# Edge attributes split in batches of 16 tiles, a table made inside a loop, and fewer pauses between scatters

**Profile.** The page is one execution under the profiler, slowest core; times in us unless marked ns, Lnnn a source line. Parts: engine busy times, 40 slices in busy tenths (PEclk is TensorE's granted clock), DMA queues, the critical chain, the costliest instruction groups (busy, mean ns, idle before and its releaser), DMA issues.

```text
span 6518.0 us, 89020 instructions
## 1 busy us (share of the span) xinstructions
PE 4829.3 (74%) x23849; PEld 3403.9 (52%) x23850; DVE 4743.5 (73%) x6566; ACT 2239.0 (34%) x4540; POOL 3495.3 (54%) x4276
## 2 busy tenths in 40 slices
PE   8825999983888843377774776777778999965558
PEld 4414888872776733333332665666666555851213
DVE  9796886553777869899997888888885000259897
ACT  5623444431555423355553222222205000133334
POOL 0087887777777457789995677777740000000000
PEclk9998999996999965599997888878888999958777
DMA  9983444444889579952234566666641444136674
GB/s 248 281 212 70 139 139 139 139 133 151 282 281 305 200 250 323 301 159 87 71 104 152 198 217 215 218 218 219 219 116 47 146 153 150 35 88 198 183 209 134
DMA packets 724465, 1161.53 MB, mean 178 GB/s; under 512 B 275824, under 2 KB 491353, under 8 KB 710204
## 3 DMA queue, kind: packets, MB, share of 16 engines
q1 hardware_dynamic: 362610, 558.94, 29.7%
q0 software_dynamic: 128608, 306.51, 14.8%
q10 hardware_dynamic: 232938, 292.36, 13.2%
HBM read 672.52 MB, written 484.93 MB: 178 GB/s over the span
## 4 chain that ended last, share of the span: by engine, by line
DVE 30%; PE 29%; POOL 19%; issue 11%; DMA 6%; ACTq 2%; ACT 1%; SPq 1%; DVEq 0%; POOLq 0%
POOL slots_by_block_pair L941 13%; PE psall L1680 8%; PE psall L1532 8%; DVE arena L2218 7%; DVE arena L2227 6%; DVE arena L2192 6%; DMA arena<-table_x,arena 4%; POOL arena L983 4%; PE psall L1613 4%; DVE arena L2281 3%; DVE arena L2424 3%; POOL idle L943 2%; ACTq L1129 1%; DMA arena<-counts 1%; PE psall L1397 1%
## 5 line engine op out<-in xcount | busy, mean ns | idle before, releaser
L972 POOL DMA_INDIRECT slots_by_src<-arena,pos_s x806 | 1335.6, 1657 | 251.0 <-POOL idle L974 177.3
L983 POOL DMA_INDIRECT arena<-table_x,arena x856 | 954.9, 1116 | 359.2 <-issue 240.6
L941 POOL DMA_INDIRECT slots_by_block_pair<-arena x806 | 833.8, 1034 | 562.4 <-DVE arena L1994 314.5
L1590 PE MATMUL psall<-arena 128*65 128x312 f32 (+3 forms) x3000 | 895.1, 435 | 257.6 <-DVE arena L2227 257.5
L1613 PE MATMUL psall<-arena 128*125 128x256 f32 x1712 | 583.3, 514 | 339.0 <-DVE arena L2281 339.0
L1140 ACT ACTIVATE arena<-psall 128x250 f32<-128x250 f32 (+2 forms) x1002 | 327.4, 368 | 1442.9 <-PE psall L1625 1041.1
L1532 PE MATMUL psall<-arena 128*128 128x250 f32 x2880 | 650.1, 381 | 211.6 <-DVE arena L2172 116.0
L1590 PEld LDWEIGHTS psall<-arena 128*65 128x65 f32 (+1 forms) x3000 | 348.0, 129 | 804.0 <-DVE arena L2227 488.6
L1505 PE MATMUL psall<-shared_w,arena 128*128 128x256 f32 x3264 | 750.5, 383 | 0.0
L1532 PEld LDWEIGHTS psall<-arena 128*128 128x128 f32 x2880 | 537.8, 191 | 324.4 <-issue 265.5
L1613 PEld LDWEIGHTS psall<-arena 128*125 128x125 f32 x1712 | 442.8, 265 | 456.4 <-DVE arena L2281 358.9
(11 more groups left out here) (327 smaller groups left out, 7464.2 us busy)
## 6 DMA issues: line engine op xcount, KB each, us to landing
arena<-counts SPq DMA_DIRECT2D x375, 312.5 KB, 3.3
arena<-slots_by_src SPq DMA_DIRECT2D x107, 1040.0 KB, 4.7
filters<-arena ACTq DMA_DIRECT2D x204, 520.0 KB
arena<-filters POOLq DMA_DIRECT2D x160, 520.0 KB
slots_by_src<-shared_on SPq DMA_DIRECT2D x8, 9230.0 KB, 76.7
weights_out<-arena ACTq DMA_DIRECT2D x125, 320.0 KB, 3.0
counts<-arena ACTq DMA_DIRECT2D x125, 312.5 KB
weights_in<-arena ACTq DMA_DIRECT2D x125, 312.5 KB
```

What stands on the lines that cost most here:

```text
L941: G.indirect_dma_start(slots_c, bass.IndirectOffsetOnAxis(ap=pos_c[:, j, q:q + 1], axis=0), rec_c[:, c, :], None).then_inc(s["scattered_c" ...
L972: G.indirect_dma_start(slots_s, bass.IndirectOffsetOnAxis(ap=pos_s[:, c:c + 1], axis=0), ring_s[:, g % SLOTS, c % TG, :], None).then_inc(r ...
L983: G.indirect_dma_start(hg[:, f % 2, j, :], None, t_x1, bass.IndirectOffsetOnAxis(ap=pay_s[:, f % 2, j, S_IDX:S_IDX + 1].bitcast(I32), axis ...
L1590: last = MM(ps[gat_bank(n, wn, h_, c)][0:F + 1, 0:z - a], rows, g["e1"][:, q % g["RE"], a:z], start=(b == 0), stop=(b == NT - 1))
```

**Old kernel.**

| what | value |
|---|---|
| runs | 6536.09, 6536.39, 6540.7 us |
| median | 6536.39 us |
| span of the profiled execution, first to last instruction | 6518.0 us |
| its own whole time | not listed apart; its span is 18.4 us under the median |
| mean granted TensorE clock | 0.875 of full |
| busy share | PE 74%, DVE 73%, POOL 54%, ACT 34% |
| first scatter, first to last instruction | 326.2 to 1546.7 us |
| filter loop on PE | 591 to 1449 us |

**Task.**

```python
# layer 0: attention over edges, 4 heads
e   = leaky_relu(a_src[src] + a_dst[dst], 0.2)
out = segment_sum(h[src] * softmax_by_dst(e), dst)
# layer 1: a filter for every edge, worked out from its 20 attributes
filt = silu(rbf @ Wf1 + bf1) @ Wf2 + bf2
agg  = segment_sum(x[col] * filt, row)
# layer 2: weighted sums in both directions, then a gate
a_in, a_out = segment_sum(feat_in[src] * iw, dst), segment_sum(feat_out[dst] * ow, src)
# layer 3: two attention layers of one head, and a small MLP
```

**Change tried.** Four things are edited. (1) The attributes are loaded and split 16 tiles at a time, in two halves of a buffer; of the four DVE steps for a batch one is done in each turn of the loop, a batch ahead. The first two loads, and the split of the first batch, are issued ahead of the first layer norm. (2) PE takes its tile of `apart` at an address worked out in a register. (3) The tile table is made in the filter loop, in 14 parts, from turn 107 on; SP stores it after the last attribute load. (4) In both scatters the pause stands after every four (in the first scatter the last ten pauses stand after three), and its memset has 256 columns.

```diff
-        idle = sb("idle", [LANES, 64])
+        idle = sb("idle", [LANES, 256])
...
+            sp.wait_ge(s["cleared"], 1)
+            def attr_load(it):
+                if it >= 2:
+                    sp.wait_ge(s["f_step"], 4 * (it - 2) + 2)
+                c0 = GE_C * it
+                n = min(GE_C, EC - c0)
...
+                to = attr[:, it % 2, :, 0:RB]
+                sp.dma_start(to[0:112, 0:n], av[0:112, c0:c0 + n, :]).then_inc(atl[it % 2], 16)
+                sp.dma_start(to[112:127, 0:n], av[112:127, c0:c0 + n, :]).then_inc(atl[it % 2], 16)
+                sp.dma_start(to[127:128, 0:last_n], a_last[:, last0:last0 + last_n, :]).then_inc(atl[it % 2], 16)
+            for it in range(2):
+                attr_load(it)
             sp.wait_ge(s["att_ready"], 1)
...
             sp.dma_start(ends_b, d_ends.rearrange("s d -> (s d)").partition_broadcast(LANES)).then_inc(s["ends_in"], 16)
+            for it in range(2, FILTERS):
+                attr_load(it)
             sp.wait_ge(s["tab_made"], 1)
...
-            skewed(sp, EP // GE_C, SLOTS, [(attr_load, 0)], tail=4)
...
                                              rec_c[:, c, :], None).then_inc(s["scattered_c"], 16)
-                        settle(G.memset(idle[:, :], 0.0))
+                    settle(G.memset(idle[:, :], 0.0))
...
                                          ring_s[:, g % SLOTS, c % TG, :], None).then_inc(ringed[g % SLOTS], 16)
-                    settle(G.memset(idle[:, :], 0.0))
+                settle(G.memset(idle[:, :], 0.0))
...
             def turn_attr(it, sl):
-                turn_wait(pe, s["f_step"], 4, SLOTS, it, sl)
+                pe.wait_ge(s["f_step"], 4 * it + 4)
...
+                    tile = apart[:, bass.ds((it & 1) * GE_C + TG * sl + j, 1), :, :]
                     last = MM(ps[4][0:RK, j * LANES:(j + 1) * LANES],
-                              apart[:, sl % 2, j, :, :].rearrange("p q c -> p (q c)"), idnb[:, :],
+                              tile.rearrange("p j q c -> p (j q c)"), idnb[:, :],
...
             dve.sem_inc(s["att_ready"], 1)
+            def attributes(it, part):
+                whole = attr[:, it % 2, :, :]
+                of = apart[:, GE_C * (it % 2):GE_C * (it % 2 + 1), :, :]
+                if part == 0:
+                    dve.wait_ge(atl[it % 2], 48 * (it // 2 + 1))
+                    if it >= 2:
+                        dve.wait_ge(s["f_turned"], SLOTS * (it - 1))
+                else:
+                    dve.wait_ge(s["f_step"], 4 * it + part)
+                if part == 0:
+                    ins = V.tensor_copy(of[:, :, 0:3, :], whole.unsqueeze(2).to_broadcast([LANES, GE_C, 3, RB + 1]))
+                elif part == 1:
+                    ins = V.tensor_tensor(arest, whole, of[:, :, 0, :], ALU.subtract)
+                elif part == 2:
+                    ins = V.tensor_copy(of[:, :, 3:5, :], arest.unsqueeze(2).to_broadcast([LANES, GE_C, 2, RB + 1]))
+                else:
+                    ins = V.tensor_tensor(of[:, :, 5, :], arest, of[:, :, 3, :], ALU.subtract)
+                ins.then_inc(s["f_step"], 1)
+            for part in range(4):
+                attributes(0, part)
...
             for c in range(NQ + 3):
-                if c < NQ:
-                    attributes(*divmod(c, SLOTS))
+                if c and c <= 4 * (FILTERS - 1):
+                    attributes((c - 1) // 4 + 1, (c - 1) % 4)
                 if c >= 3:
                     filter_out(*divmod(c - 3, SLOTS))
                 if c < 4 * NT:
                     sort_block(*divmod(c, 4))
                 elif c < 4 * NT + 7:
                     sort_places(c - 4 * NT)
+                elif c < 4 * NT + 21:
+                    tile_table(c - 4 * NT - 7)
```

More of the change, by code:

```diff
@@ L495, in gnn_kernel @@
         ctl = [sem(f"ct_ld{n}") for n in range(4)]
-        atl = [sem(f"attr_ld{n}") for n in range(SLOTS)]
+        atl = [sem(f"attr_ld{n}") for n in range(2)]
         fst = [sem(f"filt_st{n}") for n in range(SLOTS)]
@@ L2085, in _ @@
                 .then_inc(s["as_made"], 1)
-            dve.wait_ge(s["ends_in"], 32)
-            link(V.tensor_copy(tnum, tnum_i[:, :]))
-            for j in range(12):
-                link(V.tensor_scalar(tjunk, ends_b, tnum[:, j:j + 1], None, ALU.is_le))
-                link(V.tensor_reduce(tcol[:, 0, j:j + 1], tjunk, AX, ALU.add))
-            link(V.tensor_copy(tint, tcol[:, 0, :].rearrange("p (g j) -> p g j", j=TG)))
-            bits, more = tcol[:, 1, 0:3].bitcast(I32), tcol[:, 2, 0:3].bitcast(I32)
@@ L2095, in _ @@
-            link(V.memset(tword, 0))
-            link(V.tensor_scalar(bits, tint[:, :, TG - 1], 1.0, None, ALU.add))
-            link(V.tensor_scalar(tword[:, 0:3], bits, FREE_BIT, None, ALU.logical_shift_left))
-            for j in range(TG):
-                link(V.tensor_scalar(bits, tint[:, :, j], 7, None, ALU.bitwise_and))
-                link(V.tensor_scalar(more, bits, BANK_BIT + 3 * j, None, ALU.logical_shift_left))
-                link(V.tensor_tensor(tword[:, 0:3], tword[:, 0:3], more, ALU.bitwise_or))
@@ L2102, in _ @@
-            link(V.tensor_scalar(ends_i, ends_b[0:1, :], 1.0, None, ALU.add))
-            dve.sem_inc(s["tab_made"], 1)
-            def attributes(it, sl):
-                whole = attr[:, sl, :, :]
-                part, rest = apart[:, sl % 2, :, :, :], arest[:, sl % 2, :, :]
-                dve.wait_ge(atl[sl], 48 * (it + 1))
-                turn_wait(dve, s["f_turned"], 1, SLOTS, it, sl, back=2)
-                V.tensor_copy(part[:, :, 0:3, :], whole.unsqueeze(2).to_broadcast([LANES, TG, 3, RB + 1]))\
-                    .then_inc(s["f_step"], 1)
-                turn_wait(dve, s["f_step"], 4, SLOTS, it, sl, c=1)
-                V.tensor_tensor(rest, whole, part[:, :, 0, :], ALU.subtract).then_inc(s["f_step"], 1)
-                turn_wait(dve, s["f_step"], 4, SLOTS, it, sl, c=2)
-                V.tensor_copy(part[:, :, 3:5, :], rest.unsqueeze(2).to_broadcast([LANES, TG, 2, RB + 1]))\
-                    .then_inc(s["f_step"], 1)
-                turn_wait(dve, s["f_step"], 4, SLOTS, it, sl, c=3)
-                V.tensor_tensor(part[:, :, 5, :], rest, part[:, :, 3, :], ALU.subtract).then_inc(s["f_step"], 1)
+            bits, more = tcol[:, 1, 0:3].bitcast(I32), tcol[:, 2, 0:3].bitcast(I32)
@@ new lines, in tile_table @@
+            def tile_table(part):
+                if part == 0:
+                    dve.wait_ge(s["ends_in"], 32)
+                    link(V.tensor_copy(tnum, tnum_i[:, :]))
+                elif part <= 12:
+                    j = part - 1
+                    link(V.tensor_scalar(tjunk, ends_b, tnum[:, j:j + 1], None, ALU.is_le))
+                    link(V.tensor_reduce(tcol[:, 0, j:j + 1], tjunk, AX, ALU.add))
+                else:
+                    link(V.tensor_copy(tint, tcol[:, 0, :].rearrange("p (g j) -> p g j", j=TG)))
+                    link(V.memset(tword, 0))
+                    link(V.tensor_scalar(bits, tint[:, :, TG - 1], 1.0, None, ALU.add))
+                    link(V.tensor_scalar(tword[:, 0:3], bits, FREE_BIT, None, ALU.logical_shift_left))
+                    for j in range(TG):
+                        link(V.tensor_scalar(bits, tint[:, :, j], 7, None, ALU.bitwise_and))
+                        link(V.tensor_scalar(more, bits, BANK_BIT + 3 * j, None, ALU.logical_shift_left))
+                        link(V.tensor_tensor(tword[:, 0:3], tword[:, 0:3], more, ALU.bitwise_or))
+                    link(V.tensor_scalar(ends_i, ends_b[0:1, :], 1.0, None, ALU.add))
+                    dve.sem_inc(s["tab_made"], 1)
```

37 lines of the change are left out of this document (12 added, 25 removed).

**Estimate beforehand.** POOL's first scatter was taken as the bound, ahead of the PE-bound filter loop; 68.8 us off for the pauses less 4 for longer casts gave 65, so 6536.4 - 65 = 6471 us, range 6440 to 6505.

**After the run.** The edit saved 0.98% of the run time.

The changed kernel takes 6479.02 us (median of four, 6470.15 to 6493.06) beside 6536.24 for the kernel before on the same chip: a ratio of 0.9902, 95% interval 0.9875 to 0.993. A second set of runs, on a chip where the kernel before took 6556.73, gave 6488.81 and 0.9897 (0.9875 to 0.992). So it is faster by 1%, 57 us; the forecast was 65 off and 6471.

The account below looks back on a forecast made before the run.

Parts of the forecast that it names:

- What ends last: Before the pair counts: POOL's first scatter ends last, with 92 us to give before the filter loop takes its place.
- The gaps: First scatter: 0.30 us idle between plain scatters, 0.31 for a pause's memset; 1150.9 us against 1219.7, 68.8 shorter.
- Rival 2: First scatter: the pause was free, only the longer memset counts, 15 us more, 6551; chance 0.08 together with rival 1.
- rival 4: First scatter: each long cast holds its scatters, 16 us lost instead of 4, time 6483; chance 0.12 for 6478 to 6488.
- rival 1: Layer 0's attention: a held scatter delays SP's store, 6519 or 6574; slower 0.08 (with Rival 2), part lost 0.07 (with register work).
- the pair counts, whose length stays as it is: Stage after the first scatter: the chain still passes through POOL into it, and its length does not change.
- The longer casts: DVE's split by 16 tiles: holds scatters 0 to 0.025 us more on some 650, 0 to 16 us; 4 taken.
- scatters, as before: 833.8: First scatter: the 806 scatter instructions themselves take 833.8 us, unchanged, in the sum of 1150.9.
- Edit 1's and 3's worth on the path: Filter loop: 75 us less DVE work and a loop 29 us sooner, both worth nothing while the scatter ends later.
- rival 3: Filter loop takes over: 6415 if gaps vanish (6415 to 6455: 0.08), or 6532 if register work is twice its upper end, unhidden.
- The second scatter's pause: Second scatter, beside pair counts and masks: off the path, priced at nothing, with 27 us of cover before SP's store.
- The register work: PE's tile addresses in the filter loop: 0 us taken, hidden behind queued matrix work; at most 59 us unhidden.

Follow-up runs that it names:

- e1: The changed kernel with the old pause, a memset of 64 columns after every scatter, in both scatters: 6548.58 us, ratio 1.0019.
- e6: The kernel before, split still four tiles at a time, with no pause in the first scatter and the old one in the second: 6438.21 us.
- e2: The kernel before with the new pause alone, 256 columns behind four scatters, in both scatters: 6444.65 us.
- e7: The kernel before with the new pause alone in both scatters, run again for its own trace: 6443.64 us.
- e9: The kernel before with the tile table in the filter loop and the new pauses, split still four tiles at a time: 6455.03 us (kernel before there: 6556.73).
- e11: The changed kernel once more, unaltered, on a chip where the kernel before took 6556.73 us: 6488.81 us, ratio 0.9897.
- e8: The changed kernel with VectorE's scan of each sort block issued twice in a row: ratio 0.9909.
- e12: The changed kernel with each sort block's predicated copy right behind its scan instead of one turn later: 6432.21 us, ratio 0.9865.
- e4: The changed kernel with no pause in the first scatter and the old one in the second: 6427.38 us, ratio 0.9823.
- e5: The changed kernel with the old pause in the first scatter, the new one kept in the second: 6538.37 us, ratio 1.0022.

**Why the prediction was right, and where not.**

**What ends last** was right: POOL's first scatter, by the chain and by SP's queue. e1 shows it from the other side: the small load comes 33 us sooner, and nothing is gained.

**The gaps** were right to the row: 0.30 between plain scatters, and a pause of 0.33 to 0.34 in the rows (0.36 on average) for the 0.31 taken. Rival 2 falls. The sum came to 1159.7 for 1150.9 + 4: memsets 73.5 instead of 63.2, idle 258.7 instead of 253.9, scatters 827.5 instead of 837.8. At the records' load that is 61.6 for 65.

**The size of the whole.** 6479 is 8 us over the forecast and in the bracket that I gave to rival 4. Taken off the median, 61.6 leaves 6475, within the runs' spread of it. The span shows less because the 18.4 us between before's span and its median do not lie around the span. The profiled execution of after has 6483.25 with a span of 6481.5, so 1.75 lie around it; if the same holds for before, its execution was itself some 16 us faster than the listed ones, 6 to 15 of that in its pair counts. The traces agree: from the records' load to the end before takes 4970.3 us, the two of the changed kernel 4995.3 and 4995.7, ten others 4978.9 to 4990.2, and e6, with rival 1, 5017.4. Whether "the pair counts, whose length stays as it is" was right can't be read from the two traces of before and after alone. Why the changed kernel is at the long end there is open.

**The longer casts.** "The change here is between 0 and 0.025 us on some 650 scatters", of which I took 4 us. For what the split's steps hold directly that was right: 4.8 us in before, 8.9 and 15.3 in the two traces of the changed kernel. I hadn't priced that the short pauses wait for the casts too (12.8 us in e1). The steps themselves are shorter than I took, 2.25 us a batch for 2.9; the two casts:

```profile
L2053 DVE CAST arena<-arena 128x1008 bf16<-128x1008 f32 x50 | 35.7, 714 | 1.3 <-DVE arena L2130 0.2
L2057 DVE CAST arena<-arena 128x672 bf16<-128x672 f32 x50 | 26.5, 530 | 1.2
```

What failed is the term "scatters, as before: 833.8". With the new pauses and the split of four tiles the scatters take 800.8 (e2), 802.5 (e7) and 801.2 us (e9), 31 to 33 less; with the batches they take 827.5 and 832.2, nearly as before. In time the batches cost 33.8 us against e9 (e11). I had set scatters against the mean length of DVE's instructions, as if the two met at random. They are in step: the scan's end sets the scatters' time, and what DVE does a turn later is met nearly each time (23 and 25 of 25 copies held a scatter in the two traces of the changed kernel) or almost never (4 and 3 with the pause alone). By luck of the pause the kernel without batches passes the predicated copy, and the kernel with them does not. So the forecast came right in part by luck: some 32 us that the new pause gains by its step and 26 to 31 that the batches lose, neither of them in the sum, nearly cancel. Rival 4's sign was right, and its mechanism is about half of what the batches cost; the other half is the copy. The Trainium skill (SBUF - State Buffer, Who interferes with whom) says that GpSimd and a VectorE instruction of certain kinds (casts in a two-port mode, and beside a GpSimd instruction that reads SBUF also those with two SBUF inputs) exclude one another, and that the second to come waits for the whole instruction. The 0.76 to 0.81 us by which a held scatter ends after a scan or a predicated copy agree, and e8 and e12 show that behind these the wait ends with that one instruction. Why the batches shift the step, by which of their four instructions or by what comes with them, stays open.

**Edit 1's and 3's worth on the path** was right at nothing with the split of 16, but only because the scatter stayed long. With it short (e7, e6) the filter loop decides, as rival 3 had it, and an earlier loop is worth something: e4 got to 1443.1, e6 not below 1457.6.

**The second scatter's pause** at nothing was right (e5, e1). **The register work** at nothing too: PE was busy 853.79 of 860 us.

**Rival 1** did not decide here, but e6 shows that it can, with 34 us.

**What to carry to other kernels.**

When a chain of short GpSimd DMAs ends last, read each long one against the VectorE instruction that it began in: the means hide that the two engines fall into step. Then look at what VectorE issues one turn after the long instruction, since moving that by a turn took 13 to 22 us off the first scatter here (e12). And run each edit of a bundle alone: here one edit carried the gain and another took a third of it back.

**What the runs showed of the hardware that I had not expected.**

- A scatter that began inside a scan or a predicated copy on VectorE ended 0.76 to 0.83 us after that instruction (572 in 14 traces), also with another of the two behind it; two scans back to back held two scatters once each, not one twice.
- Casts held scatters at two places: one that began inside a cast of the batch ended 0.82 to 0.84 us after it (212 of 1008 or 672 columns), one that was running when the cast began often 0.10 to 0.13 us after it (109). The bias, which reads PSUM, did not hold them: the 1941 that began well inside it took 0.96 us at the median.
- The step between the engines was the same in each of two traces of one kernel: 1030 and 1036 ns with the pause alone, 1127 and 1129 in the changed kernel, 1128 with its first pause alone.
- GpSimd's short memsets grew, too, from 171 to 187 ns on average, when VectorE's casts became four times as wide; nearly all of it is in some 30 memsets that met the widest cast.
- One scatter was held 412 us in the changed kernel's attention and 504 us in e6's, where VectorE leaves almost no gap (busy 728.6 of 731 us); each of the 14 traces has one such hold, of 286 us or more, and each ended 0.83 to 0.87 us into a pause of VectorE of 1.2 to 2.8 us.
- The first scatter began at 298 to 307 us in three traces and at 321 to 327 in all others, with no change ahead of it. The cause is open.
